# Moving an embedding half, a modulation, a bias row and the TensorE fillers in a conditioned transformer block on eight cores

## The diff under test

The counts of fillers change at eight places. The shift half of the second sequence's embedding goes behind the first sequence's q and k projections; the first two stacks go ahead of the second modulation, which loses its own fillers. The lower part of the q,k bias row, one VectorE operation before, becomes a ScalarE operation and a GpSimd addition, in `rot` as scratch. The q,k,v weights are rounded in the reverse order of halves. One small load goes ahead of a large one, a ScalarE zeroing goes between two roundings of q and k, and the addition of the last bias row waits for the first gelu.

```diff
-WARM = {"start": 26, "sum": 2, "condition": 4, "rows": 1, "ada": 8, "turn": 10, "affine": 3, "modulation": 2, "stacks": 3, "turn2": 6, "hidden": 5}
+WARM = {"start": 26, "sum": 2, "condition": 8, "rows": 2, "ada": 5, "turn": 10, "affine": 0, "modulation": 2, "stacks": 2, "turn2": 3, "hidden": 2}
             load_x(0)
+            sp.dma_start(vec[:], vecs).then_inc(ld["vec"], 16)
             load_ada(0, ada1_in)
-            sp.dma_start(vec[:], vecs).then_inc(ld["vec"], 16)
...
             inverse_rms(0)
+            pool.wait_ge(brow_chosen, 1)
+            pool.wait_ge(scaled, NT)
+            gp.tensor_tensor(brow_r[:, brow_qk], rot[0:BIAS_ROWS, 0, 0], brow[:, brow_qk], ALU.add).then_inc(brow_qk_ready, 1)
...
+            pool.wait_ge(g_ready, 1)
             add_row(0, R_F2, xh2_ready, b2_added)
...
             nc.scalar.copy(brow_r[:, brow_qk], brow[:, brow_qk]).then_inc(brow_rounded, 1)
-            for k in range(KD):
+            act.wait_ge(brow_rounded, 2)
+            act.wait_ge(row_chosen, 2)
+            nc.scalar.activation(rot[0:BIAS_ROWS, 0, 0], brow_r[:, brow_qk].bitcast(F32), ACT.Copy, scale=lower_row[:]).then_inc(brow_chosen, 1)
+            for k in range(KD)[::-1]:
                 upper_weight("qkv", k)
...
+            upper(0, 0)
             act.wait_ge(emb_done, 2 * NB)
             zero(wq[:].rearrange("p k n -> p (k n)"))
-            for t in range(NT):
-                upper(0, t)
+            upper(0, 1)
             stack(0, range(4))
...
             affine(0, 0)
-            lower_bias(2, brow_qk)
             scale_x(1)
...
-                    keep_warm(WARM["modulation"], mb[2][:, 1] if n else s2[:, 1, 1])
+                    if n == 0:
+                        keep_warm(WARM["modulation"])
...
-            embedding(1)
+            embedding(1, range(1))
             keep_warm(WARM["affine"])
             project_qk(0, 0)
             project_qk(0, 1)
+            embedding(1, range(1, 2))
             project_v(0)
-            modulation(1, mb[1][:, 0], range(KD))
-            keep_warm(WARM["stacks"], mb[2][:, 1])
             stack(0, range(1))
             keep_warm(WARM["stacks"], mb[2][:, 1])
             stack(0, range(1, 2))
-            keep_warm(WARM["stacks"], mb[2][:, 1])
+            modulation(1, mb[1][:, 0], range(KD))
             stack(0, range(2, 4))
```

More of the change, by code:

```diff
@@ L179, in build @@
         masks_ready, brow_rounded, brow_ready = sem("masks_ready"), sem("brow_rounded"), sem("brow_ready")
+        brow_chosen, brow_qk_ready = sem("brow_chosen"), sem("brow_qk_ready")
         squared, rin_s, rin_ready, gained, scaled, x1_ready = (
@@ L491, in upper_weight @@
             def upper_weight(n, piece):
-                if piece == 0:
+                if piece == (KD - 1 if n == "qkv" else 0):
                     act.wait_ge(ld["w" + n], 16)
@@ L528, in exp @@
                     act.wait_ge(wqk_lower, KD)
-                    act.wait_ge(brow_ready, 2)
+                    act.wait_ge(brow_qk_ready, 1)
                 nc.scalar.activation(prob[:, G % 2, h], score_bank(G, h), ACT.Exp, scale=1.0 / float(np.sqrt(HD))).then_inc(exped, 1)
@@ L678, in lower_qk @@
             def lower_qk(k):
-                dve.wait_ge(w_upper["qkv"], k + 1)
+                dve.wait_ge(w_upper["qkv"], KD - k)
                 raw, hi, lo = (w["qkv"][:, k, 0:2 * D] for w in (w_raw, w_hi, w_lo))
@@ L1015, in project_qk @@
                         if b == 0 and t == 0:
-                            pe.wait_ge(brow_ready, 2)
+                            pe.wait_ge(brow_qk_ready, 1)
                         mm(o, ones_r[0:BIAS_ROWS, 0:P], brow_r[:, brow_qk], False, True).then_inc(qk_done, 1)
```

## What the kernel has to compute

```python
def _L0_cond_ref(x, c, w_proj, b_proj, rms_weight):
    cq = _activation_quant(c)          # c: (16, 1, 256)
    wq = _weight_quant(w_proj)         # ternary, (512, 256)
    emb = jnp.einsum('btc,dc->btd', cq, wq) + b_proj
    scale, shift = jnp.split(emb, 2, axis=-1)
    return _rmsnorm(x, rms_weight) * (1.0 + scale) + shift

def _L1_cond_ref(x, cond, ...):        # x: (16, 256, 256), 16 heads of 16
    h = _ada_norm(x, cond, ln1_g, ln1_b, ada1_w, ada1_b)
    q, k, v = split_heads(h @ wq + bq), split_heads(h @ wk + bk), split_heads(h @ wv + bv)
    q, k = rotary(q), rotary(k)
    attn = softmax(where(mask, q @ k.T / sqrt(16), -inf))
    x = x + merge_heads(attn @ v) @ wo + bo
    h = _ada_norm(x, cond, ln2_g, ln2_b, ada2_w, ada2_b)
    return x + gelu(h @ ff_w1 + ff_b1) @ ff_w2 + ff_b2

def _ada_norm(x, cond, g, b, w, bw):
    shift, scale = jnp.split(cond @ w + bw, 2, axis=-1)
    return _layer_norm(x, g, b) * (1.0 + scale[:, None, :]) + shift[:, None, :]
```

## Where the time went without the edit

| what | value |
|---|---|
| time, median of 3 (lowest, highest) | 109.66 us (109.4, 110.79) |
| profiled execution: its time, and span of its slowest core | 109.64 us, 107.8 us |
| spans of cores 0 to 7, us | 104.8, 107.4, 107.8, 107.6, 105.0, 107.4, 105.3, 105.5 |
| mean granted clock of cores 0 to 7 | 1.0, 0.984, 0.984, 0.984, 1.0, 0.984, 1.0, 1.0 |
| busy share: TensorE, VectorE, ScalarE, GpSimd | 95%, 75%, 62%, 43% |
| granted TensorE clock in 40 slices of the span, tenths | 9999589999999999999999999999999999999999 |
| chain that ended last: TensorE, ScalarE, VectorE | 81%, 9%, 4% |

### Its profile

How to read it: one execution, slowest core, us unless ns; L and a number is a source line. 1 busy time by engine, 2 the same in 40 slices (tenths; PEclk the granted TensorE clock), 3 DMA queues, 4 the chain that set the end, 5 groups by cost and what they waited for, 6 DMA issues and landing times.

```text
span 107.8 us, 2202 instructions; the slowest of 8 cores (104.8 to 107.8 us)
## 1 busy us (share of the span) xinstructions
PE 101.9 (95%) x788; PEld 87.1 (81%) x788; DVE 80.9 (75%) x203; ACT 67.3 (62%) x132; POOL 46.3 (43%) x71
## 2 busy tenths in 40 slices
PE   5999999999999999999799989999989999999990
PEld 5997998768998787977577666867767999999980
DVE  1849577989989988697689879898872994759611
ACT  4927530964698976699979977559669750355100
POOL 7703309343661883689140831995710084200000
PEclk9999589999999999999999999999999999999999
DMA  2999995094000000000000000000000000020011
GB/s 68 238 244 297 357 368 182 0 271 122 0 0 0 6 3 0 0 3 0 6 0 0 0 0 6 0 0 0 3 6 0 0 0 0 6 97 0 0 49 49
DMA packets 4544, 6.42 MB, mean 60 GB/s; under 512 B 689, under 2 KB 3124, under 8 KB 4534
## 3 DMA queue, kind: packets, MB, share of 16 engines
q1 hardware_dynamic: 4496, 6.27, 19.2%
q0 software_dynamic: 32, 0.01, 0.1%
q10 hardware_dynamic: 6, 0.00, 0.0%
HBM read 5.76 MB, written 0.52 MB: 58 GB/s over the span
## 4 chain that ended last, share of the span: by engine, by line
PE 81%; ACT 9%; DVE 4%; issue 3%; POOL 0%; ACTq 0%; POOLq 0%
PE s L975 40%; PE mb L975 24%; PE po L975 8%; PE s L1053 3%; ACT prob L530 3%; PE mb L1104 3%; DVE tok_q L804 1%; DVE h_parts L749 1%; ACT stk_q L518 1%; ACT wq L518 1%; ACT apart L518 1%; PE mb L1053 1%; PE mb L993 1%; ACT w_hi L495 1%; ACT stk_q L535 1%
## 5 line engine op out<-in xcount | busy, mean ns | idle before, releaser
L804 DVE TENSOR_REDUCE tok_q<-s 128x2 fp32r<-128x512 f32 x32 | 21.7, 688 | 3.5 <-PE s L975 3.0
L530 ACT ACTIVATE prob<-s 128x512 f32<-128x512 f32 x32 | 17.5, 600 | 4.3 <-PE s L975 4.2
L975 PE MATMUL s<-ones_r 128*128 128x256 f32 x62 | 13.3, 371 | 1.1 <-POOL ones_r L311 1.1
L975 PE MATMUL s<-h_parts,w_hi 128*128 128x256 f32 x64 | 12.5, 286 | 0.5 <-DVE h_parts L749 0.5
L975 PEld LDWEIGHTS s<-ones_r 128*128 128x128 f32 x62 | 11.2, 264 | 1.7 <-POOL ones_r L311 1.1
L975 PE MATMUL s<-apart,stk_q 128*128 128x256 f32 x48 | 10.4, 302 | 0.8 <-ACT apart L518 0.5
L975 PEld LDWEIGHTS s<-h_parts,w_hi 128*128 128x128 f32 x64 | 10.2, 189 | 1.2 <-DVE h_parts L749 0.7
L614 ACT ACTIVATE prob<-s,vec 128x256 f32<-128x256 f32 x16 | 7.1, 470 | 5.2 <-PE s L975 5.2
L975 PE MATMUL po<-prob,val 128*32 128x256 f32 x128 | 9.8, 390 | 0.0
L975 PEld LDWEIGHTS s<-apart,stk_q 128*128 128x128 f32 x48 | 7.4, 189 | 2.9 <-issue 1.6
L975 PE MATMUL mb<-w_hi,stk_q 128*128 128x256 f32 x32 | 9.1, 283 | 0.0
(11 more groups left out here) (190 smaller groups left out, 265.3 us busy)
## 6 DMA issues: line engine op xcount, KB each, us to landing
ada_both<-in_ada SPq DMA_DIRECT2D x2, 512.0 KB, 7.8
w_raw<-in_w SPq DMA_DIRECT2D x1, 1024.0 KB, 10.8
wp_both<-in_w SPq DMA_DIRECT2D x1, 1024.0 KB, 6.0
prob<-in_wqkv SPq DMA_DIRECT2D x1, 768.0 KB, 8.7
wp_both<-in_wproj_t SPq DMA_DIRECT2D x1, 512.0 KB, 4.2
X<-in_x SPq DMA_DIRECT2D x2, 256.0 KB, 7.4
rows<-in_rows_late SPq DMA_DIRECT2D x1, 384.0 KB, 8.1
prob<-in_wo SPq DMA_DIRECT2D x1, 256.0 KB, 7.7
```

The lines of the kernel that those rows point to most:

```text
L530: nc.scalar.activation(prob[:, G % 2, h], score_bank(G, h), ACT.Exp, scale=1.0 / float(np.sqrt(HD))).then_inc(exped, 1)
L804: v.tensor_reduce(tok_q[:, b, :, head, ROW_MAX:ROW_MAX + 1], s1[:, h % 2], AX.X, ALU.max, negate=True).then_inc(maxed, 1)
L975: return nc.tensor.matmul(o, lhs, rhs, start=start, stop=stop, skip_group_check=True)
```

## Measured

The kernel now needs 3.4% less time.

The changed kernel takes 106.17 us (median of 4, 105.83 to 110.08) against 109.53 us for the kernel before (median of 4): 0.966 of the time, 95% interval 0.957 to 0.975, or 3.36 us less. Executions in which one die ran disturbed are left out of all ratios and of the times from the experiments on, by which the changed kernel has 106.02 us. The profiled execution took 106.33 us.

The account below looks back on a forecast made before the run. TensorE's instruction order and VectorE were taken to bound the kernel, the slowest core setting the time. With the clock kept, 2.3 + 0.3 + 0.2 = 2.8 us saved; with the loss kept, 1.5 us; forecast 106.9 us, range 105.7 to 109.0.

Parts of the forecast that it names:

- The clock, forecast at 2.3 us: Fifth and sixth slice, 10.8 to 16.2 us: with five more fillers ahead and three fewer inside, the slowest core falls 2.3 us.
- The step's condition: No core loses its clock any more; if one still does, 0.4 us is counted for three of eight fillers.
- The middle term: Before the first rotation: the bias row's 0.73 us leaves VectorE, so the first score comes 0.3 to 0.7 us earlier.
- The late term: Ahead of the late transposes: three of six fillers removed save 0.36 us, counted at 0.2; GpSimd has slack.

## Afterwards

### Why the prediction was right, and where its terms were not

The forecast of 106.9 us (105.7 to 109.0) held the measured 106.17 us, but its sum came out through terms that were off in both directions.

**The main cause is the middle stage, more than the clock.** With the stage between the first transposes and the first scores changed alone, cores that keep TensorE's clock end 1.5 us earlier (105.4 to 103.9 us), and the time falls from 109.35 us, the kernel before on the same chip, to 107.18 us (ratio 0.983, interval 0.962 to 1.004, so this time is loose). On a core that keeps its clock the stretch shrinks by 1.71 us, from 13.82 to 12.11 us; 0.3 us of it are given back in the groups of heads behind, which then take 45.9 instead of 45.6 us up to VectorE's lower parts of h. What it hangs on most is the bias row: put back on VectorE alone, the kernel takes 108.38 us against 106.02 us, and 2.36 us are lost again. The late part alone (three fillers fewer at each of two late places, and the last bias row's addition behind the first gelu) is worth 0.95 us. The early filler counts (five more ahead of the first embedding matmuls, three fewer between its halves) are worth 0.56 us when changed alone, or 0.96 us by what is lost when they alone are undone. Not run by themselves were the small load, the zeroing, the reversed rounding, and the bias row's move in the old order.

**The clock, forecast at 2.3 us, was mis-sized.** The step took the whole difference between the slowest core and a core at full clock for the clock's price. TensorE's timelines of these two cores before show what is in it: the first matmul on the weights' sums, the first embedding matmul and the first modulation matmul, on core 2,

```profile
6.82 0.70 PE L975 MATMUL s<-w_st,all_ones 128*128 128x1 f32 x4
...
9.65 0.40 PE L975 MATMUL mb<-wq,cq_hi 128*128 128x256 f32 x2
...
13.81 0.71 PE L975 MATMUL s<-condT,ada_both 128*128 128x2 f32 x4
```

and on core 7:

```profile
6.27 0.50 PE L975 MATMUL s<-w_st,all_ones 128*128 128x1 f32 x4
...
8.89 0.40 PE L975 MATMUL mb<-wq,cq_hi 128*128 128x256 f32 x2
...
11.68 0.61 PE L975 MATMUL s<-condT,ada_both 128*128 128x2 f32 x4
```

The weights come later to the slow core, and by the first embedding matmul, with both cores at full clock until then, it is 0.76 us behind. The fillers, embedding and pauses that ran at 1.2 GHz cost 1.37 us (4.16 against 2.79 us from the first embedding matmul to the first modulation matmul). Against this the five added fillers take 0.6 us in TensorE's order, the three removed give 0.36 us back, and with the early counts changed alone cores that keep the clock end 0.5 us later. The step's condition, that no core loses its clock, did not hold either: in the profile after, two cores lost it from about 14 us, in the fillers ahead of the first transposes, twelve of which take 2.91 us there. None of its eight cores had weights as late as the four slow ones before (first sums at 6.73 us at the latest, against 6.81 us), so that the new counts keep the clock of a late core from 10 to 14 us is seen in other kernels only. By medians the slowest core stood 2.1 us behind the cores at full clock before, 0.6 us after, 1.0 us with the early counts changed alone, and 2.1 us again with them undone. Less the 0.5 us that they cost, the early counts are worth 0.6 to 1.0 us; the times, 0.56 and 0.96 us, fit that, but neither is clear of noise.

**The middle term, forecast at 0.3 to 0.7 us, was too small,** 1.5 us on cores that keep the clock. The step held that the rotation is late by VectorE alone. The line that it read, on the slowest core, already has 0.38 us of idle VectorE ahead of the rotation, and on a core that keeps its clock VectorE waited there for TensorE:

```profile
21.27 0.69 DVE L767 TENSOR_TENSOR rot<-s,rope_sb 128x512 f32<-128x512 f32 x1 [0.48 <-PE s L975]
```

Half an embedding and the fillers that left TensorE's order ahead of the projection gave 1.09 us, and the second modulation's half and its fillers that went from ahead of the first stack, less the embedding half put there, 0.61 us. The row's removal had to come with it: in the new order the row on VectorE costs 0.95 us even where it pushes nothing under GpSimd. That it would cost 2.36 us and not 0.7 us was seen only with it put back. It slides VectorE's scaling of x under a GpSimd subtraction (1.91 instead of 0.88 us), the rotation comes 1.8 us later, TensorE pauses for 0.43 and 0.30 us ahead of the stacks, and on five of eight cores the clock falls at 30 us. With that subtraction held back behind the scaling, the kernel takes 106.97 us. The pauses are gone then, but the clock still falls from about 28 us on four cores; that the pauses cost the clock, and how much of the 1.41 us is the clock's, is not shown.

**The late term, forecast at 0.2 to 0.36 us, was too small** because "GpSimd has slack" looked at GpSimd's time and not at whom it delays. Its addition of the last bias row stood beside VectorE's two lower parts of h, 1.73 us, of which 1.41 us were on the chain that ended last; moved behind the first gelu it leaves them at 0.76 us. With the late part alone cores that keep the clock gained 0.7 us. The Trainium skill, "SBUF — State Buffer", section "Who interferes with whom", says that a VectorE instruction with two SBUF inputs contends with a GpSimd instruction that reads SBUF, that the ports they share are an exclusive lock, and that the order of issue decides who blocks. The traces agree: the scaling (X and the gain) and the lower parts (h and its upper part) read SBUF twice and are held, 0.88 to 1.91 us and 0.76 to 1.73 us; each time the one of the two operations that was issued while GpSimd's ran is the long one (1.51 us beside 0.48 us, and 1.40 us beside 0.41 us); and the rotation, which takes one input from PSUM, stays at 0.68 us beside the same subtraction.

So 2.3 us were counted for the clock, against 0.6 to 1.0 us found, and 0.5 us for the rest (0.3 and 0.2 us), against about 2.2 us on cores that keep the clock (1.5 and 0.7 us). The errors cancelled, and that the number came so near is luck. What stays open is the exact share of the early counts, and how much of the middle stage's gain each of its moves brings.

### What to carry to other kernels

Before a difference between cores is booked to the clock, line the cores up at the same early matmul: a late load and a lost clock can fall on the same core. When work is moved off an engine, ask not only how long it took, but which neighbour's operation it had pushed under which other engine's; here an operation of 0.73 us was worth 2.36 us. Count what fillers cost each core and what they save the slowest one: here the early ones cost 0.5 us on cores that keep the clock and took 1.1 to 1.5 us off the slowest core's lag. Thin fillers where the real work has become dense, and then look at the clock of every core there: from 22 to 34 us the changed kernel kept it on all eight cores of its profile, and with one VectorE operation put back five of eight lost it.

### What the runs showed of the hardware

The clock fell to half while the records show TensorE busy without a gap: on core 2 before, 4.00 of 4.00 us from 10 to 14 us at a granted clock of 0.58. Ahead of it, from 6.82 to 8.2 us, lay matmuls of one and two columns with two fillers among them; core 7 had the same from 6.27 us and kept its clock, so these alone do not decide it. Which cores it struck went with the weights' arrival: in the four profiled kernels with the old early counts all seven cores whose first sums started at 6.81 us or later lost the clock between 10 and 14 us, and none of the 25 others, up to 6.72 us, did. With the new counts four cores between 6.82 and 6.93 us kept it from 10 to 14 us, but two of them lost it from about 14 us (0.70 and 0.72 over 14 to 18 us), and one at 7.34 us ran at 0.50 from 10 to 22 us. That second place, from 14 us, struck cores under old and new counts alike, so the new counts move the risk and don't end it.
